# Another order for the tail of a fused attention and MoE-LoRA kernel, with a tile of its own for each result

### What is the reference?

```python
x = x + jnp.tanh(g_xattn[0]) * _L0_xattn_ref(_layernorm(x), ctx_4096, ...)
x = x + jnp.tanh(g_ffn[0]) * _L0_ffn_ref(_layernorm(x), ...)
...
def _L0_ffn_ref(x, base_W, base_b, router_W, router_b, A, B, expert_map):
    base_out = jnp.einsum('btd,od->bto', x, base_W) + base_b
    logits = jnp.einsum('btd,nd->btn', x, router_W) + router_b
    probs = jax.nn.softmax(logits, axis=-1)
    topk_p, topk_i = jax.lax.top_k(probs, E)
    mapped = expert_map[topk_i]
    onehot = (mapped[..., None] == jnp.arange(E)).astype(x.dtype)
    w = jnp.einsum('btk,btke->bte', topk_p, onehot)
    h = jnp.einsum('btd,erd->bter', x, A)
    lora = jnp.einsum('bter,eor->bto', h * w[..., None], B) * SCALING
    return base_out + lora
```

### What was edited?

The order of calls on TensorE and VectorE is another; the four chunks of `base(7)` are issued as three and one, with two `lora_out` between them; the results are written to eight tiles of SBUF, six of them parts of qk, whose last readers are the attention scores, and `result` no longer waits for stores. The ring of x1b stays at two tiles.

```diff
@@ -301,7 +301,8 @@
         hwT_bank = Kb[:, :]
         hw = p_norm
         x1b = [flat(s_sb), flat(bm)]
-        out_ring = [flat(p_exp), out_more[:, :]]
+        out_tile = [flat(p_exp), out_more[:, :]] + [
+            qk[:, j // 2, 2 * (j % 2):2 * (j % 2) + 2, :, :].rearrange("p h a k -> p (h a k)") for j in range(2, B)]
 
         @block.sync
         def _(sp):
@@ -474,7 +475,7 @@
 
             for j in range(B):
                 sp.wait_ge(f_out, j + 1)
-                sp.dma_start(out[:, j, :], out_ring[j % 2]).then_inc(stored[j % 2], 16)
+                sp.dma_start(out[:, j, :], out_tile[j]).then_inc(stored[j % 2], 16)
             for done in stored:
                 sp.wait_ge(done, 16 * (B // 2))
 
@@ -1295,8 +1296,9 @@
             def result(j):
                 dve.wait_ge(f_base, j + 1)
                 dve.wait_ge(f_x1b, j + 1)
-                reached(dve, stored[j % 2], 16 * (j // 2))
-                dve.scalar_tensor_tensor(out=out_ring[j % 2], in0=base_bank[j % BH], scalar=tgate[:, 1:2],
+                if j == 0:
+                    dve.wait_ge(scores_done, UNITS)
+                dve.scalar_tensor_tensor(out=out_tile[j], in0=base_bank[j % BH], scalar=tgate[:, 1:2],
                                          in1=x1b[j % 2], op0=ALU.mult, op1=ALU.add).then_inc(f_out, 1)
 
             attention_lo(UNITS - 4, 0)
@@ -1333,12 +1335,10 @@
             y_lo(6)
             y(7)
             hw_lo(0)
-            result(0)
-            result(1)
             y_lo(7)
-            result(2)
-            result(3)
             logits(1)
+            for j in range(BH):
+                result(j)
             route(1)
             hw_lo(1)
             for j in range(BH, B):
@@ -1625,7 +1625,7 @@
             for b in range(B):
                 step(GROUPS - 1, b, 1)
 
-            def base(j):
+            def base(j, chunks=range(DC)):
                 pe.wait_ge(f_w_lo, 5)
                 pe.wait_ge(f_ylo, j + 1)
                 if j == 0:
@@ -1633,7 +1633,7 @@
                 if j in (2, 3):
                     pe.wait_ge(f_x1, 5 + j)
                 reached(pe, f_out, j - BH + 1)
-                for c in range(DC):
+                for c in chunks:
                     product(base_bank[j % BH], c_tile(c_hi, j, c), c_tile(c_lo, j, c),
                             w_base_hi[:, c, :], w_base_lo[:, c, :], c == 0, False)
 
@@ -1674,20 +1674,21 @@
             base(1)
             y_transpose(6)
             base(2)
+            base(3)
             hw_transpose(0)
-            base(3)
-            for j in range(BH):
-                lora_out(j)
             y_transpose(7)
             for j in range(BH, B):
                 lora_and_router(j)
+            for j in range(BH):
+                lora_out(j)
             base(4)
             base(5)
+            base(6)
             hw_transpose(1)
-            base(6)
+            base(7, (0, 1, 2))
             lora_out(4)
             lora_out(5)
-            base(7)
+            base(7, (3,))
             lora_out(6)
             lora_out(7)
```

### What does the profiler show before the change?

How to read it: one execution, slowest core, us unless ns; L and a number is a source line. 1 busy time by engine, 2 the same in 40 slices (tenths; PEclk the granted TensorE clock), 3 DMA queues, 4 the chain that set the end, 5 groups by cost and what they waited for, 6 DMA issues and landing times.

```text
span 830.3 us, 13268 instructions
## 1 busy us (share of the span) xinstructions
PE 821.9 (99%) x4200; PEld 699.7 (84%) x4200; DVE 491.8 (59%) x919; ACT 429.9 (52%) x1065; POOL 348.3 (42%) x223
## 2 busy tenths in 40 slices
PE   8999999999999999999999999999999999999998
PEld 7888888888888888888888888888888888888876
DVE  6766666673353435555666565556655655677875
ACT  6667776676676665544444444444444444444320
POOL 0354544664556551434443344344434434432332
PEclk9999999999999999999999999999999999999999
DMA  8655555568555565766665566665666566655002
GB/s 307 199 170 151 163 158 153 165 183 268 173 163 161 173 201 161 241 193 195 188 190 193 190 198 203 203 202 177 187 193 175 178 191 188 216 166 160 32 26 77
DMA packets 147486, 147.60 MB, mean 178 GB/s; under 512 B 10992, under 2 KB 109936, under 8 KB 147056
## 3 DMA queue, kind: packets, MB, share of 16 engines
q1 hardware_dynamic: 147440, 147.02, 58.5%
HBM read 94.55 MB, written 52.43 MB: 177 GB/s over the span
## 4 chain that ended last, share of the span: by engine, by line
PE 95%; DVE 3%; DMA 1%; issue 1%; ACT 0%; SPq 0%; DVEq 0%
PE Sb L1528 7%; PE Ab L1539 7%; PE Sb L1359 7%; PE Sb L1361 7%; PE Sb L1360 7%; PE Vb L1350 4%; PE Vb L1351 4%; PE Vb L1352 4%; PE Kb L1350 4%; PE Kb L1351 4%; PE Kb L1352 4%; PE Ob L1350 4%; PE Ob L1351 4%; PE Ob L1352 4%; PE Ab L1361 3%; PE Ab L1359 3%
## 5 line engine op out<-in xcount | busy, mean ns | idle before, releaser
L536 POOL TENSOR_TENSOR bm<-bias,maskneg 128x512 f32<-128x512 f32 x64 | 83.6, 1306 | 178.6 <-DVE s_sb L1075 178.6
L756 ACT ACTIVATE p_exp<-s_sb,negmax 128x128 f32<-128x128 f32 x256 | 99.8, 391 | 76.5 <-DVE negmax L1077 76.5
L499 POOL TENSOR_TENSOR w_lo<-w_raw,w_hi 128x1280 fp32r<-128x1280 f32 (+1 forms) x29 | 87.0, 2999 | 116.4 <-ACT w_hi L626 116.4
L626 ACT ACTIVATE A_hi<-Ab 128x512 fp32r<-128x512 f32 x64 | 38.3, 598 | 164.0 <-PE Ab L1539 164.0
L1075 DVE TENSOR_TENSOR s_sb<-Sb,bm 128x512 f32<-128x512 f32 x62 | 42.8, 690 | 121.6 <-PE Sb L1528 121.6
L626 ACT ACTIVATE U<-Sb 128x512 f32<-128x512 f32 x90 | 53.9, 599 | 64.4 <-PE Sb L1361 64.0
L527 POOL TENSOR_TENSOR o_lo<-o_raw,o_hi 128x512 fp32r<-128x512 f32 x32 | 52.5, 1639 | 45.0 <-ACT o_hi L626 45.0
L626 ACT ACTIVATE w_hi<-w_raw 128x512 fp32r<-128x512 f32 (+3 forms) x68 | 60.1, 889 | 21.4 <-PE Kb L1361 8.2
L1539 PEld LDWEIGHTS Ab<-pT,V 128*128 128x128 f32 x512 | 66.9, 191 | 5.0
L1359 PE MATMUL Sb<-t_hi,w_lo 128*128 128x512 f32 x180 | 70.1, 389 | 0.0
L1361 PE MATMUL Sb<-t_hi,w_hi 128*128 128x512 f32 x180 | 70.0, 389 | 0.0
(11 more groups left out here) (278 smaller groups left out, 2099.7 us busy)
## 6 DMA issues: line engine op xcount, KB each, us to landing
qk_units<-unit_out SPq DMA_DIRECT2D x128, 256.0 KB, 2.9
qk<-qk_units SPq DMA_DIRECT2D x64, 512.0 KB, 4.8
p_rows<-p_blocks SPq DMA_DIRECT2D x64, 256.0 KB, 3.1
pT<-p_rows SPq DMA_DIRECT2D x256, 64.0 KB, 2.6
w_raw<-wqk SPq DMA_DIRECT2D x31, 512.0 KB, 4.1
v_raw<-wv SPq DMA_DIRECT2D x32, 256.0 KB, 4.1
o_raw<-wo SPq DMA_DIRECT2D x32, 256.0 KB, 3.9
stage<-ctxT SPq DMA_DIRECT2D x8, 256.0 KB, 5.8
```

The costliest lines, as they stand in the source:

```text
L499: pool.tensor_tensor(w_lo[:, n % 2, first:5, :], w_raw[:, n % 2, first:5, :], f32(w_hi[:, n % 2, first:5, :]), ALU.subtract).then_inc(w1_l ...
L536: pool.tensor_tensor(bm[:, :, :], bias4[:, q, :, :], maskneg[:, b:b + 1, :].broadcast_to([P, HU, S]), ALU.add).then_inc(bm_done, 1)
L626: act.activation(dst, src, ACT.Copy).then_inc(done, 1)
L756: last = act.activation(p_exp[:, i, :], s_sb[:, i, :], ACT.Exp, bias=negmax[:, i:i + 1], accum_out=rowsum[:, i:i + 1])
```

### How fast was the old version?

| quantity | value |
|---|---|
| median of 3 runs | 832.13 us |
| profiled execution, its own time | 832.1 us |
| span in the profile | 830.3 us |
| PE busy | 821.9 us (99%) |
| VectorE busy | 491.8 us (59%) |
| ScalarE busy | 429.9 us (52%) |
| GpSimd busy | 348.3 us (42%) |
| granted TensorE clock, mean of the span | 1.00 |

### What did the forecast say?

TensorE was taken to bound the tail apart from two idle stretches, with the last GpSimd add releasing the last result: result(7) starts at about 825.05 us, not 827.04, 2.0 us earlier, giving 830.2 us, range 829.2 to 831.3.

### Did it help?

About level: a run takes 0.25% less time than it did.

The changed kernel took 829.98 us, the median of 10 runs (828.63 to 830.81), against 832.12 us of the kernel before (10 runs, 831.3 to 833.58): a ratio of 0.9975, with a 95% interval of 0.9966 to 0.9984. It is 2.1 us faster.

The account below looks back on a forecast made before the run.

Parts of the forecast that it names:

- two idle stretches: TensorE ahead of the two hw transposes: 1.57 us at 801.61 and 0.61 us at 818.14, both to be filled.
- the moves of base(3) and base(6): On TensorE, base(3) goes ahead of the first hw transpose, base(6) ahead of the second, filling 2.2 us of idle.
- the prediction's sum: Tail from the second hw transpose, kept at 818.15: result(4) at 821.6, result(7) at 825.05, not 827.04; 2.0 us earlier.
- the "probs" operation held beside the fourth add: VectorE routing: "probs" held by a GpSimd add until 814.3, about as before; hw(1) ready at about 818.1.
- The case feared most: VectorE's route(1) held through both further adds in series, some 2.6 us, delaying hw(1): 832.8 us; slower overall given 0.04.
- Three matmuls fewer than before ahead of it: lora_out(4) follows nine matmuls of base(7), not twelve of base(6): result(4) starts 0.68 us earlier, at 821.6.
- the second of the last two GpSimd adds: Result(7)'s add ends 3.44 us behind result(4)'s start, at 825.05, and releases it; TensorE would allow 824.3.
- they bring little: The eight output tiles themselves were said to bring little; no size was given.
- The reason given: For the eight output tiles bringing little: no result waited for a store.

### Why was the prediction right?

**The forecast.** 830.2 us with a range of 829.2 to 831.3 us, and 2.0 us gained, were predicted; the kernel took 829.98 us, 2.14 us less than before. Times below are counted from the start of the span of a profile; a mark of the changed kernel's profile is also given with the 0.37 us added by which that profile was ahead before the tail began.

**The main cause.** Between the first hw transposes and the lora_out that use them, TensorE now has the router products of the second half to do, and ahead of both sets of transposes it has a base tile. So its two idle stretches, 1.57 and 0.61 us in the brackets of the trace before, are gone and have come back nowhere: from 797 us to the end no matmul of the changed kernel waits for another engine. The second transposes start about where they did (817.99 us, or 818.36 with the 0.37 us, against 818.14), but a whole base tile of twelve matmuls, 2.7 us, that used to follow them is already done. That is the gain: the start of TensorE's last matmul moved from 826.62 to 823.68 us, or 824.05 with the 0.37 us, which is 2.57 us earlier. Of these the last result kept 1.76 us, as GpSimd's adds now end last: result(4) starts 0.53 us earlier, and result(7) follows it by 3.53 us and not by 4.76. Neither part of the order tried alone gives any of it. With the one base tile moved ahead of the first transposes and nothing else, the kernel took 831.77 us against 831.98: the wait turned up again, 1.41 us long, behind the transposes, where the split of the transposed tile has to be waited for. With the second half of the new order alone, the eight tiles included, it took 832.05 us against 832.09: the second transposes started 2.0 us later. With the changed kernel's base(6) put back behind the second transposes it took 833.48 us against 831.98; part of that is a granted clock that fell to half in some executions, and the four executions without it took 832.23 to 833.10 us. The whole first half of the new order beside the whole second half of the old one was not run. But up to the second transposes the kernel with base(6) put back is that order, and there TensorE, early by the stretch filled before, stood idle for 2.28 us where it had been idle for 0.61. The transposes started at 817.26 us, or 818.07 with the 0.81 us by which that profile was ahead, against 818.14. So the first half only brings TensorE earlier to a wait that VectorE's routing ends at the same time, and base(6) has to stand in front of it to use the time.

**What the reason left out.** The prediction gave the moves of base(3) and base(6) as what fills the two idle stretches, and did not mention the split of the transposed tile, for which lora_out waits. By that reason base(3) alone would have closed the first stretch for good, and it did not: 1.57 us in front of the transposes became 1.41 us behind them. What covers the split in the changed kernel is that the router products of the second half now stand between the transposes and lora_out. The forecast came out because the change has that move too, and the prediction's sum started only at the second transposes.

**What was expected of VectorE's order.** It was predicted that results 0 to 3 and their adds, now ahead of the routing, would cost it nothing: the "probs" operation held beside the fourth add until 814.3 us, where it stood before, and hw ready at 818.1 us. "probs" ended at 813.97 us, or 814.34 with the profile's 0.37 us, and hw was ready at 817.66, or 818.03. The case feared most, that the routing waits through several adds in series, did not occur. With the two output tiles back, "probs" took 0.44 us and not 1.35, since it began late in one add and ended before the next could hold it, and the second transposes did not start earlier: the hold lay off the path.

**The start of result(4).** Three matmuls fewer than before ahead of it, 0.68 us, were counted, and a start at 821.6 us; it was 821.38, or 821.75 with the 0.37 us. With the fourth chunk of base(7) put back ahead of lora_out(4) the kernel took 830.72 us, and the last result started 0.69 us later by the traces. So the split of the last base tile is worth 0.7 us here, although it takes no work off TensorE.

**What sets the end.** It was said that not TensorE but the second of the last two GpSimd adds, which must wait for results 4 and 5 as there are only two tiles for their output, would release result(7). The trace after shows it: 0.48 us of waiting for that add, and result(7) 1.23 us behind the start of TensorE's last matmul, where 0.42 us had passed before. With tiles of their own for these two adds, the last result started 0.78 us earlier, as TensorE allowed, and the kernel took 829.43 us.

**The eight output tiles.** It was said that they bring little. With the two tiles back in the new order, results 2 and 6 waited for stores and started 0.6 to 0.7 us later, but the last result only 0.10 us later, and the kernel took 830.18 us. The reason given, that no result waits for a store, was true of the old order only; in the new one two results would, with slack behind them.

**What was off in size.** The sum gave the tail 2.0 us; the last result moved by 1.76 us. The second transposes were 0.2 us later than forecast (818.36 against 818.15): hw was ready at 818.03, but base(6), for whose end the prediction had a time and no sum, left TensorE only then. And from result(4) to result(7) the adds took 3.53 us and not 3.44. The profiles' other 0.37 us lie ahead of everything that was changed, where kernels with the same program differ by up to 0.8 us from one profile to another (786.06 us in the profile before, 785.25 us for the same matmul in the profile with base(6) put back). The median's 2.14 us and the 1.76 us of the trace thus agree within what the runs can tell (the interval of the ratio, 0.9966 to 0.9984, is 1.3 to 2.8 us); how the 0.4 us between them split was not settled.

### What carries over to other kernels?

An idle stretch ahead of a transposed or converted operand can be one of two on the same chain: the wait for the operand, and the wait for what is made of it behind the transpose. Independent work has to stand in front of both; here a tile moved from one side to the other only moved the wait (1.57 us in front became 1.41 us behind). When TensorE has been closed up, look at which chain of other engines ends last (here result, add, add, result), count matmuls only up to the point where that chain starts, and cut the last big block of TensorE's work there; then look whether a ring of two tiles is what strings the chain together.

### What did the runs show of the hardware that was not expected?

**A wait of TensorE of 2.28 us was followed by half the clock.** With base(6) put back behind the second transposes, TensorE stood idle for 2.28 us in the profiled execution, and the granted clock then read 0.50 from 818 to 820 us, which is 1.2 GHz, and 1.00 again from 821 us; the wait of 1.57 us in the kernel before had left it at 1.00. The transposes took 1.11 us and not 0.60, matmuls started 0.43 us apart and not 0.23, and 1.64 us were lost beside the wait. By the mean clocks it did not happen in every execution: of ten, six had a mean granted clock of 0.997 or 0.998 and took 833.39 to 835.27 us, and four had 1.00 and took 832.23 to 833.10 us. What decides between the two is not shown. The slices of 1 us read 1.00 or 0.50, and 0.63 and 0.67 in the two in which the clock changed. The Trainium skill, "TensorE: Matmul & The Clock Gate", Part 1, says the same of the gate: that it knows two states, 1.2 GHz and 2.4 GHz, and nothing between. The trace agrees.

**Which VectorE operations an add on GpSimd holds.** "probs" (60 elements in each partition, both inputs in SBUF) took 1.35 us and ended 0.08 us behind an add that had begun 0.01 us ahead of it; the same operation took 0.22 us with GpSimd idle, and 0.44 us when it began 0.36 us before the end of an add, with the two output tiles back. The results themselves, with one input in PSUM, took 0.75 us beside an add or without one. The Trainium skill, "SBUF — State Buffer", Who interferes with whom, says that a VectorE instruction with two SBUF inputs contends with a GpSimd instruction that reads SBUF, and that one with at most one such input does not, outside VectorE's two-port modes; these rows agree with both.
